# Moving the demodulation rows of the first sample, and one scaling of the second sample, inside a fused attention and feed-forward kernel

**Trace summary.** The page is one execution under the profiler, slowest core; times in us unless marked ns, Lnnn a source line. Parts: engine busy times, 40 slices in busy tenths (PEclk is TensorE's granted clock), DMA queues, the critical chain, the costliest instruction groups (busy, mean ns, idle before and its releaser), DMA issues.

```text
span 424.3 us, 8627 instructions
## 1 busy us (share of the span) xinstructions
PE 396.4 (93%) x3136; PEld 225.1 (53%) x3136; DVE 279.1 (66%) x648; ACT 294.2 (69%) x341; POOL 104.4 (25%) x115
## 2 busy tenths in 40 slices
PE   8888999999998999999999999999999999999994
PEld 7775543455554455555546455546554455652463
DVE  7645567287666776778766776778577547637555
ACT  3523698868885688857786688778785888687701
POOL 7173414100411026101620045102520051000411
PEclk9887999999999999999999999999999999999999
DMA  5399239912796339912994259922992099300321
GB/s 161 117 137 131 50 99 139 139 18 99 124 135 100 99 66 135 195 51 71 141 177 82 100 86 151 169 81 65 133 196 54 18 136 193 73 2 0 100 99 49
DMA packets 23057, 44.24 MB, mean 104 GB/s; under 512 B 3880, under 2 KB 6440, under 8 KB 22984
## 3 DMA queue, kind: packets, MB, share of 16 engines
q1 hardware_dynamic: 20768, 38.31, 52.7%
q0 software_dynamic: 1040, 3.70, 2.6%
q10 hardware_dynamic: 1200, 1.59, 2.5%
HBM read 14.17 MB, written 4.25 MB: 43 GB/s over the span
## 4 chain that ended last, share of the span: by engine, by line
PE 72%; DVE 15%; ACT 5%; issue 4%; DMA 2%; DVEq 0%; ACTq 0%; SPq 0%
PE work L1170 29%; PE o_acc L1078 22%; PE scores L1064 14%; ACT probs L530 4%; DVE y_qt L798 2%; DVE res L814 2%; PE scores L1106 2%; DVE x_t L613 2%; DVE x_t L612 2%; DVE o_n L756 1%; DMA y_q<-in_L_cond_k_weight_dram 1%; DVE y_q L770 1%; DMA x_res<-in_L_cond_u_weight_dram 1%; PE work L1255 1%; PE work L1474 1%
## 5 line engine op out<-in xcount | busy, mean ns | idle before, releaser
L530 ACT ACTIVATE probs<-scores 128x1024 f32<-128x1024 f32 x256 | 247.8, 1029 | 78.3 <-PE scores L1064 78.3
L1078 PE MATMUL o_acc<-probs,v_aug 128*32 128x512 f32 x1024 | 125.6, 598 | 1.0 <-DVE o_raw L735 1.0
L1064 PE MATMUL scores<-q_stack,k_stack 50*128 50x512 f32 x512 | 108.1, 454 | 10.6 <-ACT probs L530 8.5
L1064 PEld LDWEIGHTS scores<-q_stack,k_stack 50*128 50x128 f32 x512 | 44.3, 185 | 70.8 <-ACT probs L530 39.1
L1170 PE MATMUL work<-vs_w,x_t 64*128 64x512 f32 x384 | 56.8, 412 | 1.5 <-issue 1.4
L1078 PEld LDWEIGHTS o_acc<-probs,v_aug 128*32 128x32 f32 x1024 | 29.4, 109 | 54.0 <-issue 44.4
L1170 PE MATMUL work<-x_t,qk_w 64*128 64x512 f32 x336 | 48.4, 405 | 1.8 <-DVEq L819 1.7
L1170 PEld LDWEIGHTS work<-vs_w,x_t 64*128 64x128 f32 x384 | 37.2, 192 | 13.2 <-PE work L1170 4.5
L411 POOL TENSOR_TENSOR squares<-parts 128x512 bf16<-128x512 f32 x30 | 30.7, 1041 | 53.0 <-ACT parts L514 53.0
L369 POOL TENSOR_TENSOR rstd<-var_eps,half 128x4 f32<-128x4 f32 x8 | 8.3, 1042 | 135.2 <-DVE var_eps L631 132.8
L1170 PEld LDWEIGHTS work<-x_t,qk_w 64*128 64x128 f32 x336 | 30.9, 185 | 13.8 <-issue 5.0
(11 more groups left out here) (165 smaller groups left out, 443.8 us busy)
## 6 DMA issues: line engine op xcount, KB each, us to landing
q_stack<-parts SPq DMA_DIRECT2D x96, 128.0 KB, 5.9
k_stack<-parts SPq DMA_DIRECT2D x88, 128.0 KB, 7.5
x_res<-in_x_dram SPq DMA_DIRECT2D x8, 512.0 KB, 6.5
x_sb<-in_x_dram SPq DMA_DIRECT2D x7, 512.0 KB, 3.3
out_dram<-res POOLq DMA_DIRECT2D x7, 512.0 KB, 8.9
rows<-rows_dram SPq DMA_DIRECT2D x7, 384.0 KB, 3.4
rows<-in_cond_dram SPq DMA_DIRECT2D x8, 128.0 KB, 3.8
k_stack<-parts ACTq DMA_DIRECT2D x8, 128.0 KB, 9.8
```

What stands on the lines that cost most here:

```text
L530: nc.scalar.activation(probs[:, r % RING, pair:pair + 2, :], scores[:, pair:pair + 2, :], ACT.Exp).then_inc(exp_done, 1)
L1064: last = nc.tensor.matmul(scores[:, 2 * (u % 2) + e, :], k_stack[top:top + ROWS, t % 2, head, kt * P:(kt + 1) * P], q_stack[top:top + ROWS ...
L1078: last = nc.tensor.matmul(o_acc[DV * j:DV * (j + 1), :], v_aug[:, kt, 4 * g + j, :], probs[:, r % RING, 2 * (j % 2) + j // 2, :], start=(k ...
```

**Starting point.**

- median of three runs: 425.47 us
- the profiled execution's own time: 426.14 us
- its span: 424.3 us
- mean granted TensorE clock: 0.982
- busy share TensorE, ScalarE, VectorE, GpSimd: 93%, 69%, 66%, 25%
- TensorE's share of the chain that ended last: 72%

**Task.**

```python
x1 = layernorm_no_affine(x * s1)                    # s1, s2: the two halves of cond
dc(w, s) = rsqrt(einsum('oi,bi->bo', w**2, s**2) + 1e-8)
q = (x1 @ wq.T) * dc(wq, s1);  k = (x1 @ wk.T) * dc(wk, s1)
v = (x1 @ wv.T) * dc(wv, s1) * s2                   # also the skip
o = concat_heads(softmax(q @ k.T / 4) @ v)          # 16 heads of 16
y = (o @ ww.T) * dc(ww, s2) + (v @ wu.T) * dc(wu, s2)
out = x + dequant(int8(y) @ int8(rhs))              # per-row and per-column scales
```

**Modification.** The transposes of the demodulation rows move from behind the fold to the place right behind the last key projection, and their copies on VectorE to the place right behind norm_max. The spreading of the rows of sample 0 (rows_of_first) moves from behind the first round of scores to the place behind the fold, ahead of the flag's branch and of the scores; the copies of its result come ahead of row_shift instead of behind it. The list ORDER follows. Three of the six filler products (keep_clock) in front of the norms go. On VectorE, measure of sample 1 moves behind the first two v_and_skip, while modulate stays ahead of them.

```diff
@@ -39,7 +39,7 @@
 
     values = [("v", t, 0), ("v", t, 1)], [("v", t, 2), ("v", t, 3)]
     if t == 0:
-        return [both("row", 0) + values[0], values[1], both("xt", a), [("q", a, 0), ("k", a, 0)],
+        return [values[0], values[1], both("xt", a), [("q", a, 0), ("k", a, 0)],
                 [("q", a, 1), ("k", a, 1)], [("rhs", 0, 0)], [("norms", a, 0)], both("fold", a)]
     if t == last:
         return [values[0], values[1], both("yqt", y), both("y", z), both("ffn", y), [], both("yqt", z),
@@ -75,8 +75,8 @@
     SHIFT = 2 * 2 * 16
 
 
-    ORDER = [("cond", 0, 0), ("sums", 0, 0), ("xt", 0, 0), ("xt", 0, 1), ("sums", 0, 1), ("norms", 0, 0), ("fold", 0, 0),
-             ("rows", 0, 0), ("rows", 0, 1)]
+    ORDER = [("cond", 0, 0), ("sums", 0, 0), ("xt", 0, 0), ("xt", 0, 1), ("sums", 0, 1), ("rows", 0, 0),
+             ("rows", 0, 1), ("norms", 0, 0), ("fold", 0, 0), ("row", 0, 0), ("row", 0, 1)]
     PROLOGUE_USES = len(ORDER)
     USES_BY = []
     for t in range(B):
@@ -925,32 +925,33 @@
             low_part(0, 2)
             low_part(0, 3)
             largest_norms(0)
+            link(nc.vector.tensor_copy(demod_rows[:, 0:2, :],
+                                       ready("rows", 0, 0)[0:B, :].rearrange("b (m o) -> b m o", m=2)))
+            dve.sem_inc(work_freed, 1)
+            link(nc.vector.tensor_copy(demod_rows[:, 2, :], ready("rows", 0, 1)[0:B, 0:H]))
+            dve.sem_inc(work_freed, 1)
+            dve.sem_inc(demod_rows_ready, 1)
             bound_flag(0)
             bank = ready("fold", 0, 0).rearrange("p (c o) -> p c o", c=HC)
             dve.wait_ge(first_hi, HC + 1)
             link(nc.vector.tensor_tensor(vs_w[:, 1, :, H:2 * H], bank, vs_w[:, 0, :, H:2 * H], ALU.subtract))
             dve.sem_inc(work_freed, 1)
             dve.sem_inc(fold_ready, 1)
-            link(nc.vector.tensor_copy(demod_rows[:, 0:2, :],
-                                       ready("rows", 0, 0)[0:B, :].rearrange("b (m o) -> b m o", m=2)))
-            dve.sem_inc(work_freed, 1)
-            link(nc.vector.tensor_copy(demod_rows[:, 2, :], ready("rows", 0, 1)[0:B, 0:H]))
-            dve.sem_inc(work_freed, 1)
-            dve.sem_inc(demod_rows_ready, 1)
-            row_shift(0)
             link(nc.vector.tensor_copy(rows[:, 1:3, :], ready("row", 0, 0).rearrange("p (m o) -> p m o", m=2)))
             dve.sem_inc(work_freed, 1)
             link(nc.vector.tensor_copy(rows[:, 3, :], ready("row", 0, 1)[:, 0:H]))
             dve.sem_inc(work_freed, 1)
             dve.sem_inc(first_rows, 1)
+            row_shift(0)
 
             for t in range(B):
                 a, z, y = t + 1, t - 1, t - 2
                 if t == 0:
                     modulate(1)
-                    measure()
                 v_and_skip(t, 0)
                 v_and_skip(t, 1)
+                if t == 0:
+                    measure()
                 if z >= 0:
                     add_second(2 * z + 1)
                     invert(2 * z + 1)
@@ -1364,8 +1365,6 @@
                 scores_of(r)
                 if i in (0, 1):
                     if i == 0:
-                        if t == 0:
-                            rows_of_first()
                         pe.wait_ge(fold_ready, t + 1)
                     pair = [values(t, 2 * i), values(t, 2 * i + 1)]
                     in_row_halves(pair, 0, 0, 6)
@@ -1496,11 +1495,6 @@
             summed(bank, WU, 2).then_inc(work_ready, 1)
             projected("q", 0, 1)
             projected("k", 0, 1)
-            pe.wait_ge(work_freed, USE[("norms", 0, 0)] - NW + 1)
-            keep_clock(work[:, USE[("norms", 0, 0)] % NW, :], 6)
-            norms(0)
-            norms_transposed(0)
-            skip_matrix(0)
             pe.wait_ge(demod_ready, 1)
             for n, ms in enumerate(((WV, WW), (WU,))):
                 bank = claim("rows", 0, n)
@@ -1508,6 +1502,12 @@
                     for g in range(HC):
                         last = transpose(bank[0:B, i * H + g * P:i * H + (g + 1) * P], demod[:, m * HC + g, :])
                 last.then_inc(work_ready, 1)
+            pe.wait_ge(work_freed, USE[("norms", 0, 0)] - NW + 1)
+            keep_clock(work[:, USE[("norms", 0, 0)] % NW, :], 3)
+            norms(0)
+            norms_transposed(0)
+            skip_matrix(0)
+            rows_of_first()
             row_maxima(0, PROLOGUE_USES)
 
             for t in range(B):
```

**After the run.** New time over old: 0.9935, so faster.

| | kernel before | changed kernel |
|---|---|---|
| median (lowest to highest) of 20 runs, us | 429.09 (424.72 to 433.22) | 425.26 (422.25 to 429.43) |
| the profiled execution's own time, us | 426.14 | 425.12 |
| its span, us | 424.3 | 423.3 |
| mean granted clock | 0.982 | 0.983 |

The ratio of the changed kernel to the kernel before is 0.9935, with a 95% interval of 0.9909 to 0.9961. On 429.09 us that is a gain of 2.8 us (1.7 to 3.9). The median before that the prediction started from, 425.47 us, came from three runs; twenty lie 3.6 us higher.

What follows compares the result with a forecast made beforehand. The prediction took TensorE to be bound by waits between the fold and the first values, then by a low clock. Its terms, 1.2 + 1.4 + 1.3 - 0.7 - 0.6 = 2.6 us saved, gave 422.8 us, range 420.9 to 425.6 us.

Steps and rivals of the forecast that it cites:

- Idle time ahead of the values: TensorE between fold and first values: 1.2 of 1.67 us idle goes, less 0.7 us for the fold's wait for a bank.
- Spreading at full clock: Spreading products of the demodulation rows, 2.82 us at clock 0.53: about 1.4 us saved at full clock, estimated as half.
- First value products at full clock: First twelve value products: 2.93 us before, 1.67 us later at full clock, so 1.3 us saved.
- The late measure: Second x's measure behind two copies of values may hold up superround two's transposes: 0.6 us charged for the unhidden part.
- Most of the lead lasts: From the values to the kernel's end: TensorE carries the chain, so most of the 2.6 us saved should last.
- The rival forecast of 426.3 us: Longer idle ahead of the fold drops the clock for fold and spreading; with later normalisation, 426.3 us; no separate chance given.

**Why the prediction was wrong in its level and in the size of its steps.**

The measured gain is 2.8 us of 429.09 (ratio 0.9935, interval 0.9909 to 0.9961), against a forecast saving of 2.6 us. That the sum came near is luck, since its steps missed in both directions: the low clock was expected to go from the first value products and did not in the profiled execution, the late measure cost more than was charged, and the waits together with a term that was left out gave more. The gain's main cause is that the copies and the spreading of the demodulation rows (the product that copies them to all 128 partitions) moved into time in which TensorE had been waiting: for VectorE's copies of the rows (0.81 us before) and for the first key stack's transfer (0.92 us before). In the profiled executions the first value products begin 3.22 us earlier. With the spreading alone put back behind the first scores, TensorE waited 1.46 us for the key stack again, the values began 1.61 us later than in the changed kernel, counted from the product behind norm_max, and the ratio was 0.9973 instead of 0.9935. The traces show this; the times only support it, since the two intervals overlap.

**The level.** The forecast of 422.8 us was set from a median before of 425.47 us over three runs; over twenty it is 429.09. As a share of its own base the forecast was a fall of 0.6%, close to the 0.65% that the ratio shows. The measured 425.26 us lies in the range of 420.9 to 425.6, but against 429.09 the forecast time would be a fall of 1.5%, more than twice the measured one. The number was tied to a base that three runs could not give.

**Idle time ahead of the values (1.2 us, less 0.7 us for the fold's bank).** The prediction took most of TensorE's waits away and let the fold, the product of the value and skip weights, wait for a bank that the first copy of the rows frees. Met in kind, mis-sized. TensorE waited 0.92 + 0.81 us before and 0.35 + 0.38 us after, a net of 1.0 us where 0.5 was forecast. The wait for the bank was 0.35 us and not 0.7, since a part of the copy ran beneath TensorE's product behind norm_max.

**Turning the rows.** This term was missing. The transposes of 0.82 us left the stretch between norm_max and the values and went ahead of the norms, where they take the time of the three fillers that went (0.82 and 0.83 us of transposes and fillers there, 1.50 us of fillers before).

**Spreading at full clock (1.4 us).** Met, with 1.36 us. From its start to the next instruction it took 2.90 us before (39.41 - 36.51) and takes 1.54 us after (35.09 - 33.55).

**First value products at full clock (1.3 us).** This step failed: the prediction took it that with the waits gone the first twelve passes run at the higher clock. In the profiled execution the clock fell within them all the same: 36.50 to 39.40 us had 0.59. The first twelve passes took 2.27 instead of 2.93 us, the next eight 1.94 instead of 1.55, and from the first values to the second pair it is 6.22 us after (42.41 - 36.19) and 6.43 us before (45.84 - 39.41). So 0.2 us came of 1.3.

It is not so in every execution. The changed kernel with fillers at the second sample's transposes is the same kernel up to there, and in its trace the twelve passes took 1.66 us and the way to the second pair 4.76 us, 1.7 us less than before. Of the four traces with the spreading ahead of the scores, two have the fall in these products (2.27 and 2.38 us) and two have not (1.66 us both); all four with the spreading behind them have it (2.28 to 2.93 us). So the term changes from one execution to the next, and a sum cannot count on it in full. The clocks of the runs agree that some slow time went: the mean granted clock averages 0.987 over the 19 runs of the changed kernel behind the ratio, and 0.984 (17 runs) and 0.982 (16 runs) in the two sets of the kernel before that list it. On 425 us the difference is 1.2 to 1.9 us of TensorE's time at 2.4 GHz (an estimate). The clock alone does not make the gain: with fillers and nothing moved the kernel before averaged 0.988, and its ratio was 0.9969 (0.9926 to 1.0013).

**The late measure (0.6 us).** The prediction charged 0.6 us because the statistics of the second sample's layernorm, put behind the first copies of values, may hold up that sample's transposes. This step failed by size: from the second pair of values to the projections the lead fell from 3.43 us (45.84 - 42.41) to 1.36 us (56.63 - 55.27), so 2.1 us went. The transposes waited 1.48 us. Measure, root and normalisation follow each other, and the copies of the third value, which free the bank, stand behind them. The normalisation also took 2.50 instead of 1.67 us, beside GpSimd's two products for the output weights, which now start together with it. In the profiled execution the clock then fell behind this wait, and that is 1.6 of the 2.1 us: 5.23 us from the transposes to the projections, against 3.66, 3.65 and 3.64 us in three executions that had the late measure and kept the clock (with fillers in the wait, with the late measure alone, and with the spreading put back). What is left, 0.5 us, is near the charge, and so are the 0.55 us by which the projections came later in the kernel before with the late measure alone, counted from the product behind norm_max. So the prediction had the wait about right at this place and left out the fall of the clock behind it. The lead at the projections was 1.36 us, where the sum had 2.6. Without that fall it would be about 3.0 us (1.36 + 1.6, an estimate); which executions have the fall is not known, and this is how a single trace can show half of the sum while the times show 2.8 us.

Is the measure's move what cost the rest? The times do not show it: with the measure put back ahead of the copies, the ratio was 0.9886 over four runs (0.9799 to 0.9972) and 0.9942 over twelve (0.9902 to 0.9983), not told apart from 0.9935. In an execution with the clock up it made TensorE wait 1.72 us for the first value's copies instead, and 0.27 us in one where the clock fell in the first value products. The charge belongs to the measure wherever it stands, and slow value products hide it in the early place, as they did in the kernel before, where the second pair began without a wait for VectorE.

**Most of the lead lasts.** The prediction took this from TensorE's share of the chain. It is not readable from one pair of traces. The view of norm_max's tile gives the first and the last of its eight starts; before:

```profile
L687 DVE TENSOR_REDUCE norm_max<-work x8: 683/691/692, 30.4 to 350.4; 128x1 f32<-128x512 f32 x8
```

after:

```profile
L687 DVE TENSOR_REDUCE norm_max<-work x8: 682/691/692, 30.2 to 346.6; 128x1 f32<-128x512 f32 x8
```

At the last of them, near 350 us, the changed kernel leads by 3.8 us, at the end of the span by 1.0 us. Nearly all of the difference falls at one place, at a pause of TensorE with nothing that released it: at the start of the value passes in which it lies the lead is 3.51 us (364.81 - 361.30), and behind them 1.03 us (366.97 - 365.94). In the timeline of TensorE:

```profile
364.95 1.06 PE L1079 MATMUL o_acc<-probs,v_aug 128*32 128x512 f32 x6 [1.75 <-issue]
```

Such pauses had added to the lead before that: 1.38 and 1.18 us stand in the kernel before, near 132 and 224 us, and 0.78 us in the changed one, near 131 us. A single span's difference of 1.0 us therefore says little about a gain of 2.8 us; the ratio of twenty runs does.

The rival forecast of 426.3 us, by which the clock would fall before the fold already, did not come in this trace: 29.30 to 31.40 us kept a granted clock of 1.00 with 0.55 us busy of 2.10, and the spreading took 1.12 and 0.59 us.

**What to carry to other kernels.**

When an engine waits for a transfer, put there the work that needs none of it, and send the copies that this work needs ahead on the other engine: that is what paid here. A stretch at the low clock hides waits of other engines behind it; before crediting its removal in full, ask which wait ends last once the products are fast, and allow for executions in which the clock falls a little later instead. And set a predicted time from a ratio: three runs of the kernel before lay 3.6 us under the median of twenty.

**What the runs showed of the hardware.**

The fall of the clock does not follow from the wait alone. Ahead of the second sample's transposes TensorE idled 1.48 us in the changed kernel, and the clock was 0.68 in the stretch there; with the late measure alone it idled 1.49 us and kept 1.00. The same instructions, the first value products, took 2.27 us in one execution and 1.66 us in another. The changed kernel's own runs had mean granted clocks from 0.979 to 0.995. The Trainium skill, "TensorE: Matmul & The Clock Gate", section "What's actually happening", says that the number of slow products of one kernel differs from run to run and depends on the phase of the clock's gate at the kernel's start. These traces agree that the slow products differ, as the 2.27 and 1.66 us show; that the phase decides it is shown by no run here.

VectorE's normalisation is slower beside GpSimd. One of its four pieces takes about 0.4 us (median 406 ns in the kernel before), and all four took 1.37 us at 12.37 us of the changed kernel's trace, where GpSimd did nothing. For the second sample the first piece began just behind the start of a GpSimd product and took twice that, and so did the second piece, beside a second product (0.82 us each); the last, beside GpSimd's scalings, took 0.54 us. VectorE, then GpSimd:

```profile
46.62 0.82 DVE L636 TENSOR_SCALAR x_sb<-x_sb,mv,rstd 128x256 f32<-128x256 f32 x1 [1.16 <-POOL rstd L369]
```

```profile
46.55 1.47 POOL L406 TENSOR_TENSOR w_demod<-ww_t,rows 128x256 f32<-128x256 f32 x2
```

The Trainium skill, "SBUF — State Buffer", section "Who interferes with whom", says that a VectorE tensor_scalar, which such a piece is, can enter a mode that uses the pair of ports shared with GpSimd, and that in this mode whichever of the two issues first holds the pair for its whole instruction while the other waits. Whether the pieces ran in that mode is shown by no run here. The 0.82 us agrees in kind and not in full: a product of GpSimd takes 0.73 us (half of 1.47), so the first ends at about 47.28 us; the piece ended at 47.44 us, where a full wait and its own 0.4 us would end at 47.7. In the kernel before, the normalisation ran beside GpSimd's scalings, and its four pieces took 1.67 us.

TensorE also paused without a releaser: 1.38 and 1.18 us in the kernel before, 0.78 and 1.75 us in the changed one, 1.76 and 2.30 us with the late measure alone. The lengths differ between the traces, and the places only in part: the first lies near 131 to 135 us in all three, at value products. What causes these pauses stays open.
